# Int8 attention: 8-bit integer values turned in pairs, and key scaling moved to GpSimd

### Which function is being tuned?

```python
def _fq_sym(x, axis):
    s = jnp.max(jnp.abs(x), axis=axis, keepdims=True) / 127.0
    s = jnp.maximum(s, 1e-08)
    q = jnp.clip(jnp.round(x / s), -127.0, 127.0) * s
...
q = (x @ Wq + bq).reshape(1, B * N, H, hd)
kv = (cond @ Wkv + bkv).reshape(1, -1, 2, H, hd)
k, v = (kv[:, :, 0], kv[:, :, 1])
...
q = _fq_sym(q, axis=-1)
k = _fq_sym(k, axis=-1)
v = _fq_sym(v, axis=2)
attn = jnp.einsum('bhqd,bhkd->bhqk', q, k)
attn = jax.nn.softmax(attn.astype(jnp.float32), axis=-1)
attn = _fq_unsigned(attn, axis=-1)
out = jnp.einsum('bhqk,bhkd->bhqd', attn, v)
out = jnp.transpose(out, (0, 2, 1, 3)).reshape(B, N, C)
return out @ Wp + bp
```

### Which lines change?

The values are rounded in one pass by VectorE alone, in four pieces of 1024 columns, into signed 8-bit integers (the conversion rounds). TensorE turns two neighbouring 8-bit values as one 16-bit item, as it already did for the probabilities, so 64 transposes stand where 128 did, and ScalarE unpacks 1024 of them in one copy. GpSimd multiplies each key tile by its inverse scales; VectorE rounds it two slots later than before and TensorE turns it one slot later, except for the first group, whose order is the same. In the first group the value products alternate between two PSUM banks. A sixth probability buffer takes the space that the values give up; the output weights are loaded over the key scale rows and start after the scores, where they started once the last values were turned. Names of semaphores and removed helpers are left out below.

```diff
-    NPR = 5
+    NPR = 6
+    NV = SC // 1024
...
-        rows = [st.sb(f"rows{i}", [P, 1024]) for i in range(NP)]
+        rows_all = st.sb("rows", [P, SC])
+        rows = [rows_all[:, i * 1024:(i + 1) * 1024] for i in range(NP)]
...
-        prob = [st.sb(f"prob{i}", [P, SC], U8) for i in range(NPR)]
-        vq = st.sb("vq", [P, SC], BF16)
+        both = st.sb("both", [P, 2 * SC], U8)
+        prob = [st.sb(f"prob{i}", [P, SC], U8) for i in range(NPR - 1)] + [both[:, SC:]]
+        vq = both[:, 0:SC].bitcast(mybir.dt.int8)
...
-        wq = vq[:, :].bitcast(F32).rearrange("p (k n) -> p k n", n=DM)
+        wq = both[:, :].bitcast(F32).rearrange("p (k n) -> p k n", n=DM)
...
         def pairs(e):
...
+        def value_pairs(e):
+            return part(e).bitcast(mybir.dt.int8).rearrange("p (b d z) -> p b d z", b=4, z=2)
+
...
         def product_bank(tile):
...
-            return spare if what == "key product" and c == 0 and n % 2 else vp
+            return spare if c == 0 and n % 2 else vp
...
-                    elif what == "value turned" and x == CC - 1 and i == NS - 1:
-                        sp.wait_ge(s_b, use_b["value turned", CC - 1, NS - 1] + 1)
+                    elif what == "score" and x == NU * CC - 1 and i == NP - 1:
+                        sp.wait_ge(s_ad, use_a["score", x, 1] + 1)
...
             def _(pool):
-                link = Chain(pool, s_pool).after
...
-                def round_values(c, piece):
-                    pool.wait_ge(s_vs, c + 1)
-                    cols = slice((piece - 1) * (SC // 4), piece * (SC // 4))
-                    if c >= 1:
-                        pool.wait_ge(s_b, use_b["value turned", c - 1, NS - 1] + 1)
-                    pool.wait_ge(s_vc, c * NS + 2 * piece)
-                    link(pool.tensor_scalar(vT[:, cols], vT[:, cols], vstat[:, NS + 1:NS + 2], ROUND_INT, ALU.mult, ALU.add))
-                    pool.tensor_scalar(vq[:, cols], vT[:, cols], ROUND_INT, None, ALU.subtract).then_inc(s_vp, 1)
-
-                for step in order:
-                    what, c, n = step
-                    if what == "value rounded" and n >= 3:
-                        round_values(c, n)
+                for what, c, n in order:
+                    if what == "key kept":
+                        in_blocks = kf[n % KD][:, :].rearrange("p (b c) -> p b c", c=HD)
+                        inverse = stat[n % KD][:, 2, :].unsqueeze(2).to_broadcast([P, 4 * HC, HD])
+                        pool.wait_ge(s_ki, c * NS + n + 1)
+                        pool.tensor_tensor(in_blocks, in_blocks, inverse, ALU.mult).then_inc(s_kx, 1)
...
-                    mm = pe.matmul(vp[:, :], wv[:, kc, :], ctxT[:, kc, j * 512:(j + 1) * 512],
+                    mm = pe.matmul(product_bank(("value product", c, j))[:, :], wv[:, kc, :], ctxT[:, kc, j * 512:(j + 1) * 512],
...
                 def turn_values(c, m):
-                    if m < NS // 2:
-                        pe.wait_ge(s_vq, 2 * c + m // 2 + 1)
-                    else:
-                        pe.wait_ge(s_vp, 2 * c + m // 2 - 1)
+                    pe.wait_ge(s_vq, NV * c + m + 1)
...
-                                          vq[:, (4 * m + j - j % 2) * P + j % 2:(4 * m + j - j % 2 + 2) * P:2], C["ident16"][:, :])
+                                          vq[:, (4 * m + j) * 2 * P:(4 * m + j + 1) * 2 * P].bitcast(BF16), C["ident16"][:, :])
...
                 def weigh(h, j):
...
-                        evacuated(pe, ("value turned", h // HC, NS - 1))
+                        evacuated(pe, ("value turned", h // HC, NV - 1))
...
-                            pe.wait_ge(s_kk, NS)
+                            pe.wait_ge(s_vc, NS)
...
-                        if j < 4:
-                            act.wait_ge(s_vq, 2 * (c - 1) + j // 2 + 1)
-                        else:
-                            act.wait_ge(s_vp, 2 * (c - 1) + j // 2 - 1)
+                        act.wait_ge(s_vq, NV * (c - 1) + j // 2 + 1)
...
-                    act.activation(vT[:, j * 512:(j + 1) * 512], vp[:, :], ACT.Identity, bias=vbias[:, 0:1]).then_inc(s_vc, 1)
+                    act.activation(vT[:, j * 512:(j + 1) * 512], product_bank(("value product", c, j))[:, :], ACT.Identity, bias=vbias[:, 0:1]).then_inc(s_vc, 1)
...
                 def keep_turned_values(c, m):
...
-                    act.copy(values[c % 2][:, 4 * m:4 * m + 4, :].rearrange("p a b -> p (a b)"), part(e)).then_inc(s_ba, 1)
+                    act.copy(values[c % 2][:, 8 * m:8 * m + 8, :].rearrange("p (b z) d -> p b d z", z=2), value_pairs(e)).then_inc(s_ba, 1)
...
-                    link(dve.reciprocal(s[:, 2, :].rearrange("p (t h) -> p t h", h=HC), by_token))
+                    if c * NS + n >= KD:
+                        dve.wait_ge(s_kx, c * NS + n - KD + 1)
+                    dve.reciprocal(s[:, 2, :].rearrange("p (t h) -> p t h", h=HC), by_token).then_inc(s_ki, 1)
...
                 def round_key(c, n):
...
-                    in_blocks = k.rearrange("p (b c) -> p b c", c=HD)
-                    link(dve.tensor_tensor(in_blocks, in_blocks, spread(stat[n % KD][:, 2, :]), ALU.mult))
+                    dve.wait_ge(s_kx, c * NS + n + 1)
...
+                        link(dve.reciprocal(inv_v, s_v))
...
-                            dve.wait_ge(s_vp, 2 * c)
-                        dve.reciprocal(inv_v, s_v).then_inc(s_vs, 1)
-                        dve.wait_ge(s_vs, c + 1)
-                        return
-                    if piece >= 3:
-                        return
-                    if piece == 1 and c >= 1:
-                        dve.wait_ge(s_b, use_b["value turned", c - 1, NS - 1] + 1)
-                    cols = slice((piece - 1) * (SC // 4), piece * (SC // 4))
-                    link(dve.tensor_scalar(vT[:, cols], vT[:, cols], inv_v, ROUND_INT, ALU.mult, ALU.add))
-                    link(dve.tensor_scalar(vq[:, cols], vT[:, cols], ROUND_INT, None, ALU.subtract))
-                    dve.sem_inc(s_vq, 1)
+                            dve.wait_ge(s_b, use_b["value turned", c - 1, NV - 1] + 1)
+                    cols = slice(piece * 1024, (piece + 1) * 1024)
+                    dve.tensor_scalar(vq[:, cols], vT[:, cols], inv_v, None, ALU.mult).then_inc(s_vq, 1)
...
-            place(end + 1, "key rounded", c, n)
-            place(end + 4, "key turned", c, n)
+            place(end + 3, "key rounded", c, n)
+            place(end + 5, "key turned", c, n)
...
-        for piece in range(5):
-            place(ready + (piece - 1 if piece in (1, 2) else 0), "value rounded", c, piece)
-        for m in range(ns):
-            place(ready + 3 + m // 2, "value turned", c, m)
+        for m in range(half):
+            place(ready + m, "value rounded", c, m)
+            place(ready + m + 2, "value turned", c, m)
```

More of the change, by code:

```diff
@@ L1349, in int8_cross_attention_stage @@
                  "dve v_done v_copied summed sums_copied fold k_done k_kept "
-                 "eps var std normed x_turned xT_act xT_dve q_done q_kept q_rounded projected value_scale values_pool pool")
+                 "k_inverse k_scaled eps var std normed x_turned xT_act xT_dve q_done q_kept q_rounded projected")
         (s_a, s_ad, s_exp, s_b, s_ba, s_bd, s_vq, s_kw, s_ks, s_pk, s_sc,
          s_dve, s_vm, s_vc, s_sum, s_sumc, s_fold, s_kd, s_kk,
-         s_eps, s_var, s_std, s_norm, s_xt, s_xa, s_xd, s_qm, s_qk, s_qr, s_xo, s_vs, s_vp, s_pool) = (st.sem(n) for n in names.split())
+         s_ki, s_kx, s_eps, s_var, s_std, s_norm, s_xt, s_xa, s_xd, s_qm, s_qk, s_qr, s_xo) = (st.sem(n) for n in names.split())
         s_wq, s_wp = st.sem("wq_loaded"), st.sem("wp_loaded")
@@ L1358, in int8_cross_attention_stage @@
         s_zero = st.sem("queries_zeroed")
-        wp = wq
+        wp = rows_all[:, 0:KC * DM].rearrange("p (k n) -> p k n", n=DM)
         bp = kf[0]
@@ L1717, in _ @@
                 peak_v, inv_v = (vstat[:, NS + j:NS + j + 1] for j in range(2))
-                def spread(v):
-                    return v.unsqueeze(2).to_broadcast([P, 4 * HC, HD])
                 def keep_key(c, n):
```

### What did one profiled run look like?

The page is one execution under the profiler, slowest core; times in us unless marked ns, Lnnn a source line. Parts: engine busy times, 40 slices in busy tenths (PEclk is TensorE's granted clock), DMA queues, the critical chain, the costliest instruction groups (busy, mean ns, idle before and its releaser), DMA issues. The chain is left out here.

```text
span 2416.6 us, 29996 instructions
## 1 busy us (share of the span) xinstructions
PE 2177.4 (90%) x10840; PEld 1497.3 (62%) x10840; DVE 1727.4 (71%) x3453; ACT 1135.9 (47%) x1821; POOL 427.5 (18%) x320
## 2 busy tenths in 40 slices
PE   3789999999999999987899698789989689899998
PEld 2566666666666666555777346365665267687786
DVE  7858877777777768977899686487787843745444
ACT  5743465656666666653333111367777733111111
POOL 6400033333333333433000000011010100000000
PEclk9899999999999999999899799999999889899999
DMA  4341100010100010002435501245334442756651
GB/s 144 118 170 36 49 18 31 9 31 9 31 9 31 9 31 9 14 1 92 161 140 183 201 1 41 66 86 98 78 79 94 100 157 75 275 218 231 234 217 68
DMA packets 66051, 220.17 MB, mean 91 GB/s; under 512 B 7600, under 2 KB 12976, under 8 KB 55664
## 3 DMA queue, kind: packets, MB, share of 16 engines
q1 hardware_dynamic: 65904, 218.25, 27.9%
HBM read 208.27 MB, written 9.96 MB: 90 GB/s over the span
## 5 line engine op out<-in xcount | busy, mean ns | idle before, releaser
L411 PE MATMUL wide_a<-wide_w,ctxT 128*128 128x256 f32 (+1 forms) x2048 | 437.0, 367 | 2.3 <-POOL wide_eps L380 2.3
L411 PEld LDWEIGHTS wide_a<-wide_w,ctxT 128*128 128x128 f32 x2048 | 368.1, 191 | 76.3 <-issue 35.7
L393 POOL TENSOR_TENSOR wide_sums<-wide_sums,wide_s 128x512 f32<-128x512 f32 x224 | 301.4, 1345 | 461.7 <-ACT wide_s L541 448.6
L436 PE MATMUL wide_scores<-wide_q,wide_keysT 128*128 128x512 f32 x512 | 239.4, 605 | 12.0 <-ACT wide_s L537 12.0
L446 PE MATMUL wide_o<-wide_s,wide_values 128*128 128x512 f32 x512 | 232.4, 597 | 3.5 <-ACT wide_s L541 3.5
L537 ACT COPY wide_s<-wide_scores 128x512 f32<-128x512 f32 x256 | 148.4, 585 | 175.4 <-PE wide_scores L436 165.0
L1816 DVE CUSTOM_DVE_ANT_0 int_kept<-int_a,int_rows 128x1024 f32<-128x1024 f32 x128 | 155.7, 1221 | 55.7 <-PE int_a L1547 44.0
L436 PEld LDWEIGHTS wide_scores<-wide_q,wide_keysT 128*128 128x128 f32 x512 | 88.1, 189 | 148.2 <-ACT wide_s L537 87.3
L599 DVE TENSOR_TENSOR wide_top<-wide_top,wide_s 128x512 f32<-128x512 f32 x240 | 165.6, 690 | 15.2 <-ACT wide_s L537 9.4
L2275 PEld LDWEIGHTS moe_bank<-moe_xb,moe_gate_up 128*128 128x128 f32 (+1 forms) x1536 | 162.0, 183 | 8.3 <-issue 8.3
L2275 PE MATMUL moe_bank<-moe_xb,moe_gate_up 128*128 128x96 f32 (+1 forms) x1536 | 162.6, 266 | 4.3 <-issue 4.3
(11 more groups left out here) (413 smaller groups left out, 3839.6 us busy)
## 6 DMA issues: line engine op xcount, KB each, us to landing
moe_gate_up<-hbm_m_gu SPq DMA_DIRECT2D x34, 1408.0 KB, 6.0
int_rows<-key_scales SPq DMA_DIRECT2D x64, 512.0 KB, 5.5
moe_down<-hbm_m_down_a SPq DMA_DIRECT2D x34, 512.0 KB, 6.9
causal_wqkv<-hbm_wqkv SPq DMA_DIRECT2D x8, 1536.0 KB, 6.3
ctxT<-hbm_ctxT SPq DMA_DIRECT2D x4, 2048.0 KB, 16.0
ctxT<-hbm_wproj SPq DMA_DIRECT2D x8, 1024.0 KB, 7.8
ctxT_again<-hbm_ctxT SPq DMA_DIRECT2D x4, 2048.0 KB, 20.8
wide_unit<-hbm_ffn_units SPq DMA_DIRECT2D x27, 256.0 KB, 2.6
```

What stands on the lines that cost most here:

```text
L393: ins = pool.tensor_tensor(sums[0][:, :], before, part[:, j, :], ALU.add)
L411: mm = pe.matmul(a[h][:, j, cols], ctxT[:, kc, t * P:(t + 1) * P], w[g % 2][:, kc, cols], start=(kc == 0), stop=(kc == KC - 1))
L436: pe.matmul(sp_[j % 2][:, :], keysT[:, j, :], q[:, :], start=True, stop=True).then_inc(s_s, 1)
```

### What were the times without the change?

| what | value |
|---|---|
| time, median of 3 runs | 2424.61 us (2419.82 to 2425.92) |
| the profiled execution: its time, its span | 2418.43 us, 2416.6 us |
| TensorE matmuls, busy | 2177.4 us (90%) |
| VectorE, busy | 1727.4 us (71%) |
| ScalarE, busy | 1135.9 us (47%) |
| GpSimd, busy | 427.5 us (18%) |
| int8 stage: first score evacuated, last score evacuated | 1514.1 us, 1930.5 us |

### What was expected?

It took TensorE as nearest its limit in the int8 stage, 35.75 of 40 us busy. TensorE's 21 us and VectorE's 2 us, less 3 us handover and 3 us returning waits, gave 17 us: 2407 us, range 2393 to 2420.

### What happened to the run time?

Change in run time: +0.8%.

The kernel became slower: 2442.65 us, median of 3 runs (2441.61 to 2443.48), where it took 2424.61 us; ratio 1.008, 95% interval 1.006 to 1.0099. The forecast of 2407 us and its range of 2393 to 2420 us were both missed.

What follows compares the result with a forecast made beforehand.

Steps and rivals of the forecast that it cites:

- the third thing that leaves TensorE's sequence: TensorE's value transposes: waits of 10.0 us for VectorE's two-pass rounding and 5.8 us for a free bank shrink by some 8 us.
- The value products' bank: First channel group on TensorE: two PSUM banks in turn remove 7 us of the 9.2 us wait for ScalarE's evacuation.
- Half the transposes: TensorE: value transposes halve from 128 to 64, 12.5 us busy becomes about 6.3, 6 us less.
- One-pass rounding on VectorE: VectorE's value work stays about equal: sixteen one-pass pieces of 0.7 to 1.25 us for eight pairs of 1.12 and 1.26 us.
- GpSimd's key multiply: Opening keys: handing the multiply from VectorE to GpSimd adds about 1 us a key, partly hidden by the products, 3 us.
- The rival that came near the measured time: GpSimd's multiplies take well over 1 us and slow VectorE beside them: 2434 us; slower by over 0.3% had chance 0.06.
- Repayment of removed waits elsewhere: Waits removed reappear in part at the next semaphore, costing 3 us.

### Why was the prediction wrong?

**The main cause is ScalarE's copy that unpacks the turned values.** It writes its 16-bit items back and forth between two rows that are 256 bytes apart, takes 4.80 us instead of about 1.0 us, and is made 16 times in order with the exponentials. TensorE waits for it, for 47.9 us in the stage. With nothing changed but the order of access, so that it writes neighbours, the copy took 1.01 us and the kernel 2388.73 us instead of 2442.65 us, or 0.9864 of the kernel before instead of 1.008. The scattered order of writes put into the kernel before, without any 8-bit values (its values then lie in another order than the products expect; the amount of work is the same), slowed its copies from 0.59 to 2.76 us and the kernel to 1.0153 of its time. The kernel with the change and the contiguous writes is called the repaired kernel below. The Trainium skill has a rule for this in "Advanced Engine Details and Errata", section "SBUF Cachelines": SBUF has cachelines of 16 bytes, and there is a penalty where each access hits a different line. By that rule, the two pairs of copies agree in direction, 4.71 against 1.01 us and 2.76 against 0.59 us. They don't show the line size, nor that lines are the cause: only steps of 2 and 256 bytes were run, and the slow copies also have an innermost run of only two items, so the distance and the short run are not told apart.

**The step that failed** is the one on the third thing that leaves TensorE's sequence: the wait of the value transposes for VectorE's rounding and for a free bank, 15.8 us, was to shrink by 8 us. Together with a small third wait it was 17.4 us, and it grew to 33.9 us, 28.6 us of it for the copy. That step looked at what the transposes had waited for before, and not at the new copy that has to empty their bank. In the repaired kernel the same waits are 8.3 us, 9.1 us less than before, so the 8 us would have come about with a fast copy. The copy was in the diff, with its new output order, and the forecast never gave it a price; counting elements would have given 16 copies of 1.0 us for 32 of 0.59 us, a small gain, and wouldn't have seen the order either.

**The value products' bank: right, and a little undersized.** Giving the first group's value products a second PSUM bank was put at 7 us. The wait of 9.2 us for ScalarE's evacuation fell to 0.9 us. With the single bank put back, the repaired kernel took 2398.06 us on a second chip, 9.3 us more than with two banks on the first chip; by the ratios to the kernel before (0.9909 and 0.9864) it is some 11 us, and the stretch from the first score to the first value scale grew by 11.4 us. The granted clock moved with it, 0.89 in the first score phase with one bank and 0.96 with two; its share was not isolated.

**Half the transposes: right.** The value transposes went from 128 to 64, and their 12.5 us of TensorE's busy time to 7.8 us in the changed kernel and 6.8 us in the repaired one; that is 4.7 and 5.7 us less, where the forecast had 6 us. What this alone is worth in time was not isolated.

**One-pass rounding on VectorE: at the low end of the range given.** A piece takes 0.73 us, where 0.7 to 1.25 us were assumed, so 16 pieces are 11.3 us of VectorE where 19.1 us stood. The forecast had called this equal. The two passes before, 1.12 and 1.26 us, had all run beside GpSimd's own value passes (the second took from 0.69 to 1.50 us), so part of this relief may come from GpSimd's leaving and not from the single pass; no run parts them.

**GpSimd's key multiply: no cost that shows in the time.** It takes 1.05 us (median), and VectorE waits for it eight times in the opening keys, 9.3 us together. The forecast put the handover at about 1 us a key, partly hidden, 3 us in all. The first score does come 3.4 us later than before, but 0.8 us of that were there when the stage began, and with the multiply back on VectorE the first score came only 1.3 us earlier than in the repaired kernel, 1.0 us of it within the stage. So the size was met in part by luck: what else delays the first score was not found. With the multiply back on VectorE and its old places in the order, the repaired kernel took 2392.06 us against 2388.73 us, a difference within the noise, so a loss by later rounding did not take place.

**The rival that came near the measured time named another cause.** It said that GpSimd's multiplies slow VectorE beside them, and gave 2434 us; the measured time, 2442.65 us, lies on its side. In the changed kernel VectorE's scaling of the scores takes 1.22 us (median) as before, also where it overlaps a multiply, and rounding a key 0.42 us against 0.43 us. Slowed are six small steps that overlap a multiply (128x2 elements, 0.89 us instead of 0.17 us), 4.3 us in all. That is not the 0.7 us on each of 32 keys, 22 us, that the rival counted, and with the multiply left on GpSimd the repaired kernel gained 32.3 us.

**The sum.** The repaired kernel gained 32.3 us on the same chip, and the forecast had 17 us. The first score phase (first score to the first value scale) fell from 54.7 to 43.5 us, and with one bank it is 54.9 us, so that part is the second bank's. The stretch from there to the last value scale fell from 311.8 to 291.2 us. Of the gain, 9 to 11 us are thus shown to come from the second bank, and about 3 us, within the noise, from the keys. A sixth probability buffer gave nothing: with five the time was 2386.19 us. The remaining 18 to 20 us are left for the one-pass rounding, the halved transposes and the waits behind them; how they divide was not tried. Repayment of removed waits elsewhere, put at 3 us, did take place. From the first to the last score, TensorE's turns of the probabilities waited 1.7 us for ScalarE's emptying of a bank before and 10.2 us in the repaired kernel, while their 13.5 us of waits for ScalarE's copy of the keys went away; and the score products' wait for VectorE grew from 6.9 to 9.8 us. All waits of TensorE together still fell from 64.0 to 44.3 us.

### What carries over to other kernels?

When a layout change packs elements for one engine, price the unpacking on the next one, and read its access pattern from the inside out: let the innermost index of the output be the contiguous one, even if the input is then read with a step. Here an 8-bit read with a step of two bytes from PSUM cost nothing (1.01 us against 1.01 to 1.03 us for contiguous reads), and a 16-bit write with a step of 256 bytes to SBUF cost 4.7 times as much. In this stage two banks are shared by all transposes, and the time of whoever empties a bank enters TensorE's sequence in large part: 58 us more of copying (74.3 us against 16.1 us) made the changed kernel 52 to 54 us slower than the repaired one, and 57 us more (74.2 us against 17.5 us) made the kernel before 36.8 us slower. So a slow copy can set the end even on an engine that had been busy for only 30.8 of 40 us.

### What did the runs show of the hardware?

- ScalarE, 16-bit items written back and forth between two rows of SBUF that are 256 bytes apart: 3.6 to 4.2 ns more per element than written as neighbours, with and without a conversion from 8 bits.
- VectorE rounds by conversion in one pass, 32-bit floats times a scale to signed 8-bit integers, 1024 columns in 0.73 us.
- VectorE beside GpSimd's key multiply: its scaling of 1024 scores took at most 1.23 us, as it does alone, while six steps on 128x2 elements took 0.89 us each instead of 0.17 us.
- With TensorE kept waiting, the granted clock fell too: 0.62 in the 40 us after the last value scale with TensorE busy for 19.58 us, 0.84 before with 22.29 us.
